# Expert rows: a group's four shared blocks are added to the DRAM sums by one accumulating transfer instead of two

## The diff under test

The four blocks of a group are added where the fourth is ready, in one transfer of 1 MB, in place of one of 512 KB behind the second block and one behind the fourth. VectorE, which overwrites the four buffers in the next group, waits for that one transfer.

```diff
-MOE_ADDS = places(s for s in MOE if s[0] == "D" or s[0] == "SD" and s[1] < LATE_DOWN and s[2] % 2)
+MOE_ADDS = places(s for s in MOE if s[0] == "D" or s[0] == "SD" and s[1] < LATE_DOWN and s[2] == GROUP - 1)
...
             def add_shared(g, b):
 
                 n = MOE_ADDS["SD", g, b]
-                t = GROUP * g + b - 1
+                t = GROUP * g
                 pool.wait_ge(free, MOE_FREED["SD", g, b])
                 if n > 1:
                     pool.wait_ge(added, 16 * (n - 1))
                 own_wait(pool, taken)
-                pool.dma_start(moe_d[t * P:(t + 2) * P, :].rearrange("(t p) n -> p t n", p=P),
-                               sd32[:, b - 1:b + 1, :], accum_op=ALU.add).then_inc(added, 16)
+                pool.dma_start(moe_d[t * P:(t + GROUP) * P, :].rearrange("(t p) n -> p t n", p=P),
+                               sd32[:, :, :], accum_op=ALU.add).then_inc(added, 16)
...
                     if e > 0:
-                        dve.wait_ge(added, 16 * MOE_ADDS["SD", e - 1, b | 1])
+                        dve.wait_ge(added, 16 * MOE_ADDS["SD", e - 1, GROUP - 1])
```

## The computation

```python
def _L0_ffn_ref(hidden_states, gate_w, w_gate, w_up, w_down, sh_gate, sh_up, sh_down):
    E = 64; TOP_K = 6; CAP = 128
    ...
    buf = jnp.zeros((E, CAP + 1, H), x.dtype).at[eid_s, pos_c].set(x_exp[order])
    g = jax.nn.silu(jnp.einsum('ech,ehf->ecf', buf, w_gate))
    u = jnp.einsum('ech,ehf->ecf', buf, w_up)
    d = jnp.einsum('ecf,efh->ech', g * u, w_down)
    ...
    y = jnp.einsum('tkh,tk->th', out_exp.reshape(T, TOP_K, H), topk_w)
    gs = jax.nn.silu(hidden_states @ sh_gate.T)
    us = hidden_states @ sh_up.T
    y = y + gs * us @ sh_down.T
    return y
...
x = _layernorm(x + _L0_ffn_ref(x, ...), axis=-1)
```

## Baseline

| what | value |
|---|---|
| time, median of 3 runs (lowest to highest) | 2090.73 us (2080.78 to 2974.14) |
| the profiled execution: its own time | 2082.7 us |
| span of that profile | 2080.9 us |
| TensorE busy over the span | 1998.2 us (96%) |
| TensorE busy in 1400 to 1500 us, and in 1500 to 1600 us | 99.98 us, 96.17 us |
| DMA engines' busy share in 1500 to 1600, and in 1600 to 1700 us | 0.96, 1.00 |
| the 64 indirect additions (L1582), issue to landing, min/median/max | 4.8 / 6.5 / 9.6 us |
| the 12 plain additions (L1594), first and last start | 1362.4 us, 2003.2 us |

### One profiled run, no edit

How to read it: one execution, slowest core, us unless ns; L and a number is a source line. 1 busy time by engine, 2 the same in 40 slices (tenths; PEclk the granted TensorE clock), 3 DMA queues, 4 the chain that set the end, 5 groups by cost and what they waited for, 6 DMA issues and landing times. The chain is left out here.

```text
span 2080.9 us, 46058 instructions
## 1 busy us (share of the span) xinstructions
PE 1998.2 (96%) x16976; PEld 1228.5 (59%) x16976; DVE 1646.5 (79%) x3682; ACT 1028.8 (49%) x1569; POOL 725.9 (35%) x709
## 2 busy tenths in 40 slices
PE   8899999999999999999999987799999999999998
PEld 3566766666676676666667654355555555555553
DVE  5447888988888888898888888648878888878867
ACT  5334535534444453543445355435655655655545
POOL 1002233323223223332322330425565455545533
PEclk9999999999999999999999998899999999999999
DMA  6800110011011011101101122479999999999948
GB/s 224 78 23 12 45 53 30 23 53 53 0 53 53 10 43 53 43 10 53 53 3 50 43 90 76 149 188 278 277 284 283 308 286 302 281 275 296 283 96 323
DMA packets 134324, 267.24 MB, mean 128 GB/s; under 512 B 32699, under 2 KB 42939, under 8 KB 134236
## 3 DMA queue, kind: packets, MB, share of 16 engines
q1 hardware_dynamic: 110108, 226.06, 33.5%
q0 software_dynamic: 24128, 40.01, 10.0%
HBM read 208.67 MB, written 57.42 MB: 128 GB/s over the span
## 5 line engine op out<-in xcount | busy, mean ns | idle before, releaser
L167 POOL DMA_INDIRECT slot_table<-table_records,slot_of_choice x204 | 201.9, 990 | 327.8 <-PE ring L861 209.4
L861 PE MATMUL ring<-xT_split,tion_then_expert_weights 128*128 128x256 f16 x2304 | 269.2, 274 | 5.4 <-PEq L311 5.4
L861 PE MATMUL ring<-tion_then_expert_weights,xT_split 128*128 128x512 f16 x1152 | 259.5, 379 | 0.0
L831 POOL TENSOR_SCALAR_AFFINE_SELECT scratch<-scratch 128x1024 f32<-128x1024 f32 x64 | 70.5, 1102 | 536.9 <-ACT scratch L1108 536.9
L861 PEld LDWEIGHTS ring<-xT_split,tion_then_expert_weights 128*128 128x128 f16 x2304 | 222.5, 98 | 43.4 <-issue 13.8
L1092 ACT ACTIVATE scratch<-ring 128x512 f16<-128x512 f32 x224 | 130.5, 595 | 208.6 <-PE ring L861 208.3
L1582 POOL DMA_INDIRECT expert_sums<-tion_then_expert_weights,scatter_index x64 | 127.4, 1991 | 190.2 <-DMA expert_sums<-tion_then_expert_weights,scatter_index 55.2
L861 PEld LDWEIGHTS ring<-tion_then_expert_weights,xT_split 128*128 128x128 f16 x1152 | 109.0, 98 | 132.4 <-issue 7.9
L1225 DVE CUSTOM_DVE_ANT_0 quad<-quad,causal_penalty 128x128 f32<-128x128 f32 (+1 forms) x512 | 164.6, 393 | 13.7 <-PE quad L951 10.7
L1186 DVE SCALAR_TENSOR_TENSOR scratch<-ring,scratch 128x512 f16<-128x512 f32 x192 | 129.0, 683 | 50.7 <-ACT scratch L1092 50.7
L861 PE MATMUL ring<-scratch,xT_split 128*128 128x256 f16 x1152 | 133.9, 273 | 3.0 <-DVE scratch L1186 3.0
(11 more groups left out here) (246 smaller groups left out, 4012.5 us busy)
## 6 DMA issues: line engine op xcount, KB each, us to landing
gate_up_landing<-in_w_gate SPq DMA_DIRECT2D x43, 704.0 KB, 5.7
gate_up_landing<-in_w_up SPq DMA_DIRECT2D x43, 704.0 KB, 5.6
scratch<-in_w_down SPq DMA_DIRECT2D x43, 512.0 KB, 4.7
scratch<-in_w_gate SPq DMA_DIRECT2D x21, 704.0 KB, 5.5
scratch<-in_w_up SPq DMA_DIRECT2D x21, 704.0 KB, 5.7
tion_then_expert_weights<-in_w_down SPq DMA_DIRECT2D x21, 512.0 KB, 4.5
scratch<-in_w_down SPq DMA_DIRECT2D x43, 192.0 KB, 6.0
xT_in<-in_xT SPq DMA_DIRECT2D x16, 512.0 KB
```

The costliest lines, as they stand in the source:

```text
L167: pool.indirect_dma_start(self.dram, bass.IndirectOffsetOnAxis(ap=self.slot[:, tb, c:c + 1], axis=0), self.record[:, tb, c, :], None, boun ...
L861: last = pe.matmul(out_, left(a, c), right(b, c), start=(n == 0 and not onto), stop=(n == 3 * chunks - 1))
```

## Forecast, written ahead of the run

The prediction took TensorE to bound the kernel, interrupted by GpSimd's order; new waiting of 20 to 32 us, less some 5, plus 0 to 2 at the end, gave +15 to +29, about +20 on 2082.7: 2102 us, range 2084 to 2120.

## On the chip

The kernel now needs 0.72% more time.

| | before | changed |
|---|---|---|
| median time | 2084.3 us (15 runs) | 2099.54 us (15 runs, 2096.58 to 2104.71) |
| ratio to before, 95% interval | | 1.0072 [1.0056, 1.0088] |
| profiled execution: its own time, span | 2082.7, 2080.9 us | 2100.35, 2098.6 us |

The change costs 0.72%, about 15 us; the two profiled executions differ by 17.7 us. The comparison leaves out disturbed runs of the kernel before (one of its times is 2974.14 us).

What follows compares the result with a forecast made beforehand.

Steps and rivals of the forecast that it cites:

- TensorE is the bound and has no lead to spare against GpSimd's order: From 1400 to 2000 us TensorE hardly rests; one GpSimd blockage of about 10 us has just used up the gathers' lead.
- 1 MB takes 15 to 18 us: Merged addition behind the fourth block: twice the 9.0 us less some fixed part, so each blockage grows by 6 to 9 us.
- each blockage makes 5 to 8 us of new waiting: At groups 1 to 4, the longer blockage adds 4 x (5 to 8) = 20 to 32 us of TensorE waiting.
- the early additions caused some 5 us of today's stalls: Removing the six additions behind the second blocks takes some 5 us of TensorE's stalls off the new waiting.
- the blockage reaches TensorE by late gathers: GpSimd idles behind the shared addition, so the next gather goes out late; before the change, 7.4 us of TensorE waits.
- the end costs 0 to 2 us: At the kernel's end the loads of the sums start some 4 us later, of which 0 to 2 us count.
- the 1 MB might move in 10 to 12 us and so save time: Strongest opposite case: second blockage hardly grows, the first one's stalls vanish, about 2078 us; no chance of its own given.

## Review

### Why the prediction was right in its direction and range

The prediction said about 2102 us (2084 to 2120); the kernel took 2099.54, 0.72% or 15 us more than before, where +15 to +29 had been summed up. The main cause of the outcome is the longer stay of the chain of additions at the fourth block: with transfers at the same places but of half the bytes (the first two blocks left out), the kernel took 0.9953 of the time before, and with the full bytes 1.0072; the doubled length is worth about 25 us, and the six additions saved give back about 10. With the same bytes kept longer, as two halves one after the other (9.7 + 10.1 us in place of 14.4), the ratio was 1.0121. The long stay reaches TensorE because GpSimd issues the gathers in one order with the additions and VectorE can't reuse its two result buffers before the additions have landed: with three gathers issued ahead and a third buffer the same 1 MB transfers cost nothing that can be measured (1.0012 [0.9991, 1.0033]).

- That TensorE is the bound and has no lead to spare against GpSimd's order: right. Its waits for gathers grew from 7.4 to 16.7 us, in four places, behind the groups 1 to 4 that it had named.
- That 1 MB takes 15 to 18 us: nearly. It took 14.4 us in the median and up to 15.8, so a transfer grew by 5.4 us in the median, not 6 to 9; the four with gathers held behind them took 13.9 to 15.8.
- That each blockage makes 5 to 8 us of new waiting, 20 to 32 us in all: the size holds, at about 25 us by the runs, but in part by luck. Against the kernel with half the bytes the waits for gathers grew by only 14.7 us (2.0 to 16.7), 3.7 us a place; a term that the prediction had put at nothing made up for it. Behind waits of 2.92 us and more TensorE's granted clock fell to 0.50, and the following work ran at 1.2 GHz for some microseconds: 7.4 us in the four places. The Trainium skill, page "TensorE: Matmul & The Clock Gate", section "HAM oscillation — how this bites in real kernels", describes waits for data that send the array to its cold clock for the work behind them; the trace agrees, with the twelve matmuls behind a wait of 4.62 us at 4.76 us in place of 2.75.
- That the early additions caused some 5 us of today's stalls: the waits for gathers fell by 5.4 us (7.4 to 2.0) when they were left out, and the whole time by about 10, of which the bytes saved have a share that wasn't measured apart. So the size of the stalls was right, but it could not be read from the list of waits, which doesn't say what caused them. In the trace of the kernel before only one of the five, of 1.09 us at 1846.98, stands directly behind an early addition; the 1.75 us at 1898.72 stand behind a late one, and the chain of waits that ends in it leads back over seven additions, each issued when the one before had landed, the first of them that same early one:

```profile
1826.03 9.66 DMA expert_sums<-tion_then_expert_weights
...
1872.51 5.88 DMA expert_sums<-tion_then_expert_weights,scatter_index
...
1879.38 7.31 DMA expert_sums<-tion_then_expert_weights
...
1891.08 7.50 DMA gathered<-x_rows,gather_index
```

- That the blockage reaches TensorE by late gathers: true as far as it went, but it is one of two paths. The other is VectorE, which waits for an addition to land before it writes the next expert's result and so comes late with its half of the transposed hidden rows. With one gather issued ahead of the addition the time stayed at 1.0070, with three at 1.0066, with a third buffer for the experts' results at 1.0070; only with three gathers ahead and the buffer was it 1.0012. The step from "the gathers come late" to "the gathers are the cause" would have led to a wrong repair.
- That the end costs 0 to 2 us: it was 2.8 us in the profiled execution, with VectorE waiting 4.0 us for the loads of the sums; with the gathers moved, with the third buffer and with both, all with the 1 MB transfers, it was 2.5 to 3.0.
- That the 1 MB might move in 10 to 12 us and so save time: it did not; the quickest, 9.1 us, is that of group 0, with no addition between it and the next gather, and the four that matter took 13.9 to 15.8 us. What it had right is that leaving out the first blockage pays: with half the bytes the kernel took 2077.07 us.

### What to carry to other kernels

Fewer, larger transfers save transfer time (here 3.6 us a pair, 2 x 9.0 against 14.4), but in a chain where each step waits for the one before, what counts first is the longest stay in one place against the lead of what stands behind it, more than the sum. Before merging, look up that lead: if one stay of 9 us already lets a prefetch arrive 2 us late, most of 5 us more reach the engine that is the bound (here 3.7 us a place), and a clock drop may be added (here 1.9 us a place). And when a blockage is to be repaired, look for every buffer and every in-order queue that the chain holds, since closing the one that ends last in the profile may only bring the next one forward. A reordering also moves what it steps over: both reorderings here left two additions in a row before the next gather that was not moved.

### What the runs showed of the hardware that was not expected

- The clock's answer to short waits: in the two kernels compared, 2.10 us of idle left TensorE's granted clock at 1.00, 2.92 and 2.93 us were followed by 0.67 and 0.62 over the next 4 to 5 us, 4.62 and 6.23 us by 0.50. Four waits of 16.7 us in all cost another 7.4 us that way. In the kernel with only the third buffer, a wait of 2.11 us left the clock at 1.00, and one of 2.19 us was followed by 0.57 over 3.8 us, with the twelve matmuls at 4.41 us in place of 2.75:

```profile
1787.66 0.79 PE L1669 MATMUL moe_bank<-ident,gathered 128*128 128x128 f32 x4 [2.19 <-DMA gathered<-x_rows,gather_index]
1788.25 4.41 PE L1636 MATMUL moe_bank<-scratch,tion_then_expert_weights 128*128 128x512 f16 x12
```

- With the DMA engines moving about 280 GB/s in all, an accumulating transfer of 512 KB took 9.0 us in the median and one of 1 MB 14.4 us, so the second half cost 5.4 us. The quickest, 5.8 and 9.1 us, were both those of group 0, issued at 1373.88 and 1372.77; from 1372.8 to 1382 us the engines moved 114 GB/s in the kernel before and 156 GB/s in the changed one.
